# Attention projections and P·V in 64-row tiles of TensorE, PSUM evacuations first in the vector engine's order, and the quantized tokens transposed by DMA

**Trace summary.** The page is one execution under the profiler, slowest core; times in us unless marked ns, Lnnn a source line. Parts: engine busy times, 40 slices in busy tenths (PEclk is TensorE's granted clock), DMA queues, the critical chain, the costliest instruction groups (busy, mean ns, idle before and its releaser), DMA issues.

```text
span 1125.6 us, 28290 instructions; the slowest of 8 cores (1120.3 to 1125.6 us)
## 1 busy us (share of the span) xinstructions
PE 1059.7 (94%) x9138; PEld 555.4 (49%) x9138; DVE 847.7 (75%) x1311; ACT 815.0 (72%) x1142; POOL 239.6 (21%) x262
## 2 busy tenths in 40 slices
PE   2799999999999999999879999899999999999998
PEld 1455565555565555555544444444444444444443
DVE  5648888898848888888616878777777777778766
ACT  3789999899999999999995666466666665557100
POOL 3400000000000000000120222343424332432684
PEclk9999999999999999999999999999999999999999
DMA  8777668676626868666662554484444544453362
GB/s 221 204 130 183 179 185 210 181 201 186 185 50 177 197 171 199 194 189 201 150 152 85 158 181 146 147 241 114 149 142 149 152 149 150 144 152 110 111 188 93
DMA packets 84059, 183.05 MB, mean 163 GB/s; under 512 B 24816, under 2 KB 28944, under 8 KB 83920
## 3 DMA queue, kind: packets, MB, share of 16 engines
q1 hardware_dynamic: 79248, 172.52, 52.4%
q0 software_dynamic: 4240, 8.69, 5.7%
q10 hardware_dynamic: 432, 0.04, 0.0%
HBM read 164.44 MB, written 25.17 MB: 168 GB/s over the span
## 4 chain that ended last, share of the span: by engine, by line
PE 78%; ACT 8%; DVE 6%; issue 5%; DMA 2%; POOL 1%; SPq 0%; DVEq 0%; ACTq 0%; POOLq 0%
PE psC L930 17%; PE psA L948 16%; PE psS L514 11%; PE psV L531 8%; ACT probs L417 6%; PE psQ L470 5%; PE psQ L461 5%; PE psQ L477 5%; PE psA L916 5%; PE psC L948 2%; DMA xhead<-x 1%; DVE amw L1095 1%; PE psQ L489 1%; PE psQ L483 1%; PE psS L445 1%
## 5 line engine op out<-in xcount | busy, mean ns | idle before, releaser
L417 ACT ACTIVATE probs<-psS 128x1024 bf16<-128x1024 f32 x512 | 497.5, 1031 | 34.3 <-PE psS L514 21.4
L930 PE MATMUL psC<-xqT,w1q_sb 128*128 128x512 bf16 x1024 | 241.0, 379 | 0.0
L948 PE MATMUL psA<-w2q_sb,hq 128*128 128x512 fp8e4 x896 | 212.6, 379 | 8.2 <-DVE hq L1121 8.1
L834 POOL TENSOR_TENSOR h_act<-h_act,shb_sb 128x512 f32<-128x512 f32 x128 | 165.6, 1298 | 228.2 <-DVE hq L1121 197.6
L531 PEld LDWEIGHTS psV<-v_sb,probs 128*128 128x128 bf16 x4096 | 179.7, 97 | 63.8 <-issue 18.2
L514 PE MATMUL psS<-qT,kroll 64*128 64x512 bf16 x1024 | 199.6, 385 | 10.9 <-ACT probs L417 9.7
L531 PE MATMUL psV<-v_sb,probs 128*128 128x65 bf16 x4096 | 200.6, 194 | 1.4 <-ACT probs L417 0.7
L930 PEld LDWEIGHTS psC<-xqT,w1q_sb 128*128 128x128 fp8e4 x1024 | 98.6, 98 | 114.8
L1079 DVE SCALAR_TENSOR_TENSOR u_sb<-psC,cws,u_sb 128x511 f32<-128x511 f32 x128 | 95.8, 749 | 76.9 <-ACT u_sb L859 56.5
L948 PEld LDWEIGHTS psA<-w2q_sb,hq 128*128 128x128 bf16 x896 | 86.9, 98 | 116.0 <-issue 13.5
L853 ACT ACTIVATE u_sb<-psC,edge,cws 128x1 f32<-128x1 f32 x96 | 33.8, 352 | 126.9 <-PE psC L930 126.9
(11 more groups left out here) (105 smaller groups left out, 994.3 us busy)
## 6 DMA issues: line engine op xcount, KB each, us to landing
strm<-w_t SPq DMA_DIRECT2D x128, 512.0 KB, 5.3
w2q_sb<-w2q_stage SPq DMA_DIRECT2D x112, 256.0 KB, 2.7
w1q_sb<-w1q_stage SPq DMA_DIRECT2D x64, 256.0 KB, 3.1
xhead<-x SPq DMA_DIRECT2D x16, 512.0 KB, 7.7
strm<-x SPq DMA_DIRECT2D x16, 512.0 KB, 5.2
xarea<-x SPq DMA_DIRECT2D x16, 512.0 KB, 5.8
res_stage<-xarea SPq DMA_DIRECT2D x16, 512.0 KB, 3.4
xarea<-res_stage SPq DMA_DIRECT2D x16, 512.0 KB, 6.0
```

The lines of the kernel that those rows point to most:

```text
L417: s.activation(out=probs[:, (i % NP) * 1024:(i % NP + 1) * 1024], in_=psS[:, b * 1024:(b + 1) * 1024], func=AF.Exp, scale=0.125, bias=-B0) ...
L834: g.tensor_tensor(h_unit(r), h_unit(r), shb_unit(r), OP.mult).then_inc(sem("f_qa"), 1)
L930: mm = t.matmul(mbank(g), w1q_sb[:, o + cc * 256:o + cc * 256 + 128], xqTv[:, cc, tb * 512:tb * 512 + 512], start=(cc == 0), stop=(cc == N ...
L948: return t.matmul(gbank(k, j), hq[:, o:o + 128], w2q_sb[:, w:w + 512], start=(jc == 0), stop=(jc == NJC - 1))
```

**Timings so far.**

| what | value |
|---|---|
| time, median of 3 | 1125.65 us (1125.26 to 1128.76) |
| the profiled execution: its time, and the span of its slowest core | 1127.57 us, 1125.6 us |
| spans of the 8 cores | 1120.3 to 1125.6 us |
| busy share of the span: PE, DVE, ACT | 94%, 75%, 72% |
| from 60 to 560 us (attention): PE, DVE, ACT busy, of 500 us | 490.11, 404.18, 467.30 us |
| granted TensorE clock, mean of the eight cores | 0.994 to 0.997 |

**Task.**

```python
def reference(x, ...):                      # x: 8 x 2048 x 1024, f32
    xn = layernorm(x)
    return x + attn(xn) + ffn(xn)

def attn(x):                                # 16 heads of 64
    q, k, v = (x @ w.T + b for each), split into heads
    scores = einsum('bthd,bshd->bhts', q, k) * 64 ** -0.5
    scores = where(x[:, :, 0] != 0, scores, -inf)   # key mask
    return (softmax(scores) @ v) @ wo.T + wo_b

def ffn(x):                                 # 1024 -> 4096 -> 1024
    h = bit_linear(x, w1)                   # x to 8-bit steps per token, w to -1, 0, 1 by its mean
    h = silu(depthwise_conv1d(h, conv_w, conv_b))   # 3 taps along the tokens
    return bit_linear(h, w2)
```

**Modification.** The projections of q, k and v in the stream, the context transposes and P·V are all cut into matmuls that contract over 64 rows, as the scores already do, so that the stream uses one tiling of the array from end to end (until the last four steps). Each step has two phases around P·V; in a phase the two psQ banks work on opposite row halves, and they swap halves from phase to phase. P·V of a step is cut into two turns, run in two successive steps: in one turn head 0 uses one row half of the keys and head 1 the other, in the next turn the reverse. Where the halves of a bank change, PE waits until its own earlier writes have landed. The v projections of the later heads are made for two token tiles at a time. A new placement fills each step up to a fixed estimate of PE time (925 ns, 1115 ns where deadlines ask for it) and gives a psQ bank back four half steps after its last piece. In DVE's order the evacuations now stand ahead of the stream's tasks. The quantized tokens are no longer transposed on PE and copied by DVE: the sync queue (SP) issues 128 DMA transposes of 128x128 bf16, one or two behind each load of the stream, and 4 of the 16 token tiles move behind the weight sums. The probabilities have 7 buffers in place of 5.

```diff
-NP = 5
+NP = 7
...
+    strm_items, n_x = [], 0
+    for kind, tiles in (("w", 12), ("z", 4)):
+        for ch in range(NW):
+            strm_items.append((kind, ch))
+            if (ch + 4) * tiles // NW > (ch + 3) * tiles // NW:
+                strm_items.append(("x", n_x))
+                n_x += 1
+        if kind == "w":
+            strm_items += [("m", 0), ("gap", 0)]
+    assert n_x == NT
+    part_us = {"w": [1.2], "x": [0.8, 1.2, 0.4, 1.6], "m": [0.3], "gap": [10.0],
+               "z": [0.7, 0.7, 0.7]}
+    evac_us = {"k": 0.65, "q": 0.65, "v": 0.85, "t": 0.65, "m": 1.0}
+    norm_us, step_us = 1.1, 0.92
+
+    n_half = {"k": 8, "q": 8, "v": 16, "t": 1, "m": 1}
+    half_ns = {"k": 216, "q": 216, "v": 109, "t": 118, "m": 60}
+    scores_ns, pv_ns = 216, 123
+    EVAC_HALF_STEPS = 4
+    FULL = NSTEP - 4
+    pv_turn = {}
+
+    pv_at = {i: [] for i in range(HS, NSTEP + 1)}
+    for g in range(HS - 1, NSTEP):
+        if g >= FULL:
+            pv_at[g + 1].append((g, None))
+            continue
+        first = g + 1
+        if g >= NT and g % NT < 4:
+            first = g - g % NT + 4
+        pv_turn[g] = first % 2
+        for i in (first, first + 1):
+            pv_at[i].append((g, i % 2))
+    pv_groups, pv_done, pv_before, piece_turn = HS - 1, {g: g + 1 for g in range(HS - 1)}, {}, {}
+    for i in range(HS, NSTEP + 1):
+        pv_before[i], piece_turn[i] = pv_groups, pv_groups % 2
+        pv_at[i].sort(key=lambda e: e[0])
+        pv_groups += 1 if pv_at[i] else 0
+        for g, turn in pv_at[i]:
+            pv_done[g] = pv_groups
+
+    earliest, latest = {}, {}
     for it in range(NIT):
...
+    for quarter in range(1, 4):
+        for pair in range(NT // 2):
+            job = ("v", pair, quarter)
+            earliest[job], latest[job] = HS + 1, quarter * 128 + 2 * pair - 2
...
+    def place_jobs(limit_ns):
+        pieces = {i: ([], []) for i in range(NSTEP)}
+        wait_list = sorted(earliest, key=lambda jb: latest[jb])
+        free_at, cur, left, misses = [2 * HS + 4] * 2, [None, None], [None, None], []
         for step in range(HS, NSTEP):
...
+            room = limit_ns[step] - scores_ns - pv_ns * len(pv_at[step]) + 8
+            for b in range(2):
+                ready = [jb for jb in wait_list if earliest[jb] <= step]
+                if cur[b] is None and free_at[b] <= 2 * step + 1 and ready:
+                    cur[b] = ready[0]
+                    left[b] = [n_half[cur[b][0]]] * 2
+                    bank[cur[b]] = b
+                    wait_list.remove(cur[b])
+            used = [[0, 0], [0, 0]]
+            lanes = ([], [])
+            for b in sorted((b for b in range(2) if cur[b]), key=lambda b: latest[cur[b]]):
+                job = cur[b]
+                cost, total = half_ns[job[0]], n_half[job[0]]
+                while True:
+                    options = []
+                    for phase in range(2 if pv_at[step] else 1):
+                        half = (piece_turn[step] + b + phase) % 2
+                        if left[b][half] and 2 * step + phase >= free_at[b]:
+                            length = max(used[phase][b] + cost, used[phase][1 - b])
+                            length += max(used[1 - phase])
+                            if length <= room:
+                                options.append((length, -left[b][half], phase, half))
+                    if not options:
+                        break
+                    _, _, phase, half = min(options)
+                    lanes[phase].append((used[phase][b], half, job, total - left[b][half]))
+                    used[phase][b] += cost
+                    left[b][half] -= 1
+                if not any(left[b]):
+                    if step > latest[job]:
+                        misses.append(latest[job])
+                    phase = 1 if any(e[2] == job for e in lanes[1]) else 0
+                    n = max(n for n, e in enumerate(lanes[phase]) if e[2] == job)
+                    lanes[phase][n] += ("last",)
+                    cur[b], free_at[b] = None, 2 * step + phase + EVAC_HALF_STEPS
+            for phase in range(2):
+                pieces[step][phase].extend((e[2], e[1], e[3], len(e) == 5)
+                                           for e in sorted(lanes[phase], key=lambda e: e[:2]))
+        misses += [latest[jb] for jb in wait_list]
+        return pieces, misses
...
+    def place_evenly():
+        limit_ns = [925] * NSTEP
+        while True:
+            pieces, misses = place_jobs(limit_ns)
+            if not misses:
+                return pieces
+            i = max(i for i in range(HS, min(misses) + 1) if limit_ns[i] == 925)
+            limit_ns[i] = 1115
 
...
+        def x_transpose(ti, c):
+            q.wait_ge(sem("xq_w"), ti + 1)
+            o = (ti % 2) * 1024 + c * 128
+            q.dma_start(out=xqTv[:, c, ti * 128:(ti + 1) * 128], in_=qbuf[:, o:o + 128],
+                        transpose=True).then_inc(sem("xq_t"), 16)
...
+                to_transpose += [(loads[n - 4][1], c) for c in range(NCH)]
+            now = 2 if len(to_transpose) > 5 else 1
+            for ti, c in to_transpose[:now]:
+                x_transpose(ti, c)
+            to_transpose = to_transpose[now:]
...
-                s.wait_ge(sem("p_pv"), i - NP + 1)
+                s.wait_ge(sem("p_pv"), pv_done[i - NP])
...
+        def job_ready(job):
             kind, a, b = job
-            if p == 0 and prev_in_bank[job] is not None:
+            if prev_in_bank[job] is not None:
...
+                return t.matmul(ps, wqk[rows, o:o + 128], xnTv[rows, p, b * 512:(b + 1) * 512],
+                                start=start, stop=stop)
...
+            if b == 0:
+                ti, c, ps = a, p, ps[:, 0:256]
+            else:
+                ti, c = 2 * a + p % 2, p // 2
+                ps = ps[:, (p % 2) * 256:(p % 2 + 1) * 256]
+            o = b * 2048 + c * 256
+            return t.matmul(ps, xnTv[rows, c, ti * 128:(ti + 1) * 128], wv_sb[rows, o:o + 256],
+                            start=start, stop=stop, skip_group_check=True)
...
+        def half_piece(job, half, p, last):
+            kind, a, b = job
+            ps = slot(job)
+            first = first_half[job] == (half, p)
+            if first:
+                job_ready(job)
+            rows = slice(64 * half, 64 * half + 64)
+            if kind in "kqv":
+                mm = project(job, p, rows, first, last)
+            elif kind == "m":
+                mm = t.matmul(ps[:, 0:2], ones128[rows, :], tiny[rows, 2:4],
+                              start=first, stop=last)
+            else:
                 for j in range(4):
-                    mm = t.matmul(ps[:, j * 128:(j + 1) * 128], cnv[:, a % 2, j, :], identb[:],
+                    o = j * 128 + 64 * half
+                    mm = t.matmul(ps[:, o:o + 64], cnv[rows, a % 2, j, :], identb[rows, rows],
                                   start=True, stop=True)
...
+            if last:
                 mm.then_inc(sem("pq_pe"), 1)
+            return mm
...
+        def pv_mm(g, hh, qt, rows, start):
+            it, kc = divmod(g, NT)
+            o = (g % NP) * 1024 + hh * 512 + qt * 128
+            return t.matmul(psV[:, hh * 512 + qt * 65:hh * 512 + (qt + 1) * 65],
+                            probs[rows, o:o + 128], v_v[rows, kc, 2 * (it // NQB) + hh, :],
+                            start=start, stop=(kc == NT - 1), skip_group_check=True)
...
+        def pv_half(g, turn):
+            first = pv_turn[g] == turn
+            if first:
+                pv_ready(g)
+            for qt in range(4):
+                for hh in range(2):
+                    r = (hh + turn) % 2
+                    mm = pv_mm(g, hh, qt, slice(64 * r, 64 * r + 64),
+                               first and g % NT == 0 and qt == 0)
+            return mm
+
+        def pv_group(i):
+            t.wait_ge(sem("p_pv"), pv_before[i])
+            for g, turn in pv_at[i]:
+                mm = pv(g) if turn is None else pv_half(g, turn)
             mm.then_inc(sem("p_pv"), 1)
+
+        written = [None, None]
+
+        def piece_phase(i, phase):
+            turn = (piece_turn[i] + phase) % 2
+            pieces = step_pieces[i][phase]
+            if not pieces:
+                return
+            if written[1 - turn] is not None:
+                name, count = written[1 - turn]
+                t.wait_ge(sem(name), count)
+                written[1 - turn] = None
+            for job, half, p, last in pieces:
+                mm = half_piece(job, half, p, last)
+            if phase == 1:
+                written[turn] = ("p_s", i + 3)
+            elif pieces[-1][3]:
+                written[turn] = ("pq_pe", jidx[pieces[-1][0]] + 1)
+            else:
+                mm.then_inc(sem("pq_h"), 1)
+                written[turn] = ("pq_h", inc("pq_h"))
 
...
-            for job, p in step_pieces[i]:
-                piece(job, p)
-            for g in pv_at[i]:
```

(144 more changed lines are left out.)

66 lines of the change are left out of this document (21 added, 45 removed).

**After the run.** New time over old: 1.0845, so slower.

The change made the kernel slower: 1222.2 us (median of 4, 1218.6 to 1227.5) against 1126.9 us (1125.3 to 1128.8), a ratio of 1.0845 with a 95% interval of 1.0823 to 1.0866. That is 95 us more, where 32 us less were forecast. The profiled execution took 1227.5 us, its slowest core spans 1225.9 us, the eight cores 1204.0 to 1225.9 us.

What follows compares the result with a forecast made beforehand. PE set the pace in attention, with ACT to bind after the change at 0.985 to 0.99 us a step. 1125.7 - 32 + 1 gave about 1095 us, range 1085 to 1112.

Steps and rivals of the forecast that it cites:

- 32 us less: Attention stream: saving over 474 steps, each falling from 1.055 to 0.987 us.
- The rival that the prediction named: P·V cut by rows: at 0.042 us per half matmul, 16 take 0.68 us; kernel about 1175 us, slower 0.10.
- 0.2 saved: PE in each attention step: one tiling throughout removes some 0.2 us, about 0.1 each at the scores and P·V.
- The step of the prediction that failed: Attention stream: PE's step falls to about 0.85 us, below ACT's 0.975, so ACT binds at 0.985 to 0.99.
- The terms of the sum: Whole kernel: 1125.7 us, less 32 in attention, plus 1, gives about 1095 us.
- The saving at the scores: Two scores side by side hold PE 0.32 us, about 0.1 more than 0.225 for one projection matmul; one tiling removes it.
- At P·V about 0.1 us a step: Eight 65-column matmuls take 0.34 us, where 520 columns at the projection's rate take 0.23; one tiling saves the difference.
- The reading behind it: Scores and P·V on PE: the extra 0.1 us at each is the price of changing between 64-row and 128-row tiles.
- The step before was taken as 1.055 us: Attention before the change: 500 us over 474 exponentials gives 1.055 us a step, against ACT's 0.975.

**Why the prediction was wrong.**

**The main cause.** The changed kernel runs PE's queue dry. Its attention stretch has 1.75 times as many PE instructions (23,750 records against 13,590; weight loads, matmuls and semaphore waits). They arrive by DMA in blocks of 256, beside the bulk loads of the stream. Call the number of records that PE has begun when a block lands, less 256 times the block's number, the block's place; PE stops when it reaches place 443 and the block isn't there. In the kernel before PE used 27 records per us, and the latest block landed at place 419. After the change PE ran at 46 to 47 per us outside its gaps, blocks landed at 385 to 406 in the median, and 17 to 27 times a core PE stood still for up to 4 us until a block came, 40 to 60 us in all. The two factors were each taken away alone. With the bulk loads of the stream cut to an eighth ("thin loads") and PE's program untouched, the changed kernel took 1153.6 us and not 1222.2, while the same cut changed the kernel before by nothing (1127.7 us). With half of P·V's half matmuls left out, and no DMA transposes, under full loads ("half of P·V"), no stop was left and the kernel took 1150.2 us; it also has less work to do, so its time is no measure of a complete kernel. So about 69 of the 95 us are the late instructions with what follows them, and with thin loads 5 to 11 us of stops were still in.

The Trainium skill, Runtime: NRT & Kernel Launch, Instruction fetch mechanics, says that the sequencer fetches its stream in 16 KiB blocks of 256 instructions through a DMA queue of its own while it executes, and that the cost is mostly hidden, because instructions issue more slowly than blocks come. The trace agrees on the blocks (121 packets of 16 KB) and not on the hiding: here it holds at 27 records per us beside 177 GB/s and fails at 39 on average (46 to 47 outside the gaps) beside 153 GB/s.

**How the stock and the delay fit.** A packet of the instruction queue began no earlier than about place 165 in the traces before and after. From place 170 to the landing took, over all cores in attention, 4.5 us in the median before and 6.9 us at the 90th percentile; after the change 5.5 and 8.4; with thin loads 3.9 and 5.4. The 273 records from 170 to 443 last 10 us at 27 per us, and about 6 us at 45 to 47. That is an estimate from those counts: before, even a slow block comes in time; after, the median block just does and the slow ones don't; with thin loads nearly all do. The average rate isn't all of it. Each group of 16 steps has two steps with 83 and 87 records instead of about 50, in which P·V of the first four key tiles, held back until the output of the group before is out of PSUM, is worked off, and 70 of the 166 stops on the eight cores fall in the two steps behind them.

**The clock.** After a stop PE ran for a while at the lower of its two levels, 1.2 GHz: 49 to 92 us of the kernel's attention per core, against 0 to 7 before and 10 to 21 with thin loads. Steps that overlap such a stretch were together 27 to 58 us longer than 0.975 us each (3 to 11 with thin loads); some of these steps hold the stop itself, so this is not added to the stops. That the stops cause the low clock isn't shown as a whole: the kernel with half of P·V was at the lower level for 38 to 70 us a core with no stop, and its steps there were only 3 to 17 us longer in sum. What the low clock alone costs the changed kernel was not taken apart.

**The rival that the prediction named was right in its direction, not in its mechanism or size.** It said that twice the instructions would cost more time for each, 0.042 us for a half matmul, and named 1175 us with a chance of 0.10 for slower; the kernel took 47 us more than that. (By its own terms, 0.34 us added and 0.2 saved, the step would grow by 0.14 us and not 0.1; over 474 steps that is 66 us and not some 50.) A half matmul took far less: 0.015 us. The price wasn't paid at each instruction but where the block with the next ones hadn't landed. The step of the prediction that failed is "PE's step falls to about 0.85 us, below ACT's 0.975, so ACT binds: with small gaps I take 0.985 to 0.99 us a step". It priced PE's work and took it as given that instructions are there; the mean step of attention became 1.19 to 1.23 us, with 40 to 60 us of stops in it. Nothing in it looked at the instruction queue of the page before, which had the row (80 blocks, 1.31 MB).

**The terms of the sum.** The saving at the scores was there: 0.32 us became 0.21. At P·V about 0.1 us a step was forecast. The reading behind it holds: of the kernel before, 16 whole matmuls in a row take 0.59 us, so eight more cost 0.25 and not 0.34; and with P·V in halves alone put into the kernel before, its 16 half matmuls take 0.25. But in the changed kernel the next matmul after P·V mostly begins at 0.33: it is a piece in psQ, behind a wait for PE's own writes that the change puts there. So most of this saving went again; that the wait takes these 0.08 us isn't shown. The step before was taken as 1.055 us, from a stretch that holds the slow start of attention; between the 21st and the last exponential it was 1.03, so ACT's pace of 0.975 could give 26 us at most and not 32.

**Where that gain went.** In the changed kernel the median step does take 0.976 to 0.990 us, ACT's pace, as forecast (1.000 before; all from the starts of the exponentials, from those of the score matmuls 1.01 to 1.03 after and 1.03 to 1.08 before). But a kernel at ACT's pace can't make up a long step. With thin loads the steps' excess over 0.975 us still sums to 47 to 54 us (25 to 29 before). The lumps of held-back P·V are one visible part: the sixth step of each group of 16 takes 1.25 us on average, and 31 groups of them are 8 us. PE's waits for DVE to empty a bank of psQ came to 7 us on the core looked at, so the evacuations are not it. The rest is spread over many steps and wasn't taken apart. Putting DVE's order or the placement back alone was not tried.

**Which part of the change.** P·V in halves, put alone into the kernel before, took it to 1178.3 us: about half of the 95 us. It has stops of the same kind (4 to 19 us a core), and some 20 us more come from the steps in which the held-back P·V is worked off, which that kernel took over with the halves. The DMA transposes are not the cause: without them the kernel took 1223.7 us, with a memset in their stead that put the start of attention back by about 11 us, so they may cost some 10 us. P·V whole again in the changed kernel, with the shorter hold of the kernel before, removed every stop but left 1192.4 us, because its median step takes 1.105 us: it changes the tiling twice a step and keeps the projections in halves, which only pay where both banks work at once. That run suggests that the parts can't be judged one by one, and that here the projections in halves were worth having only if P·V doesn't change the tiling; it was the only run of that kind.

**What to carry to other kernels.**

Cutting matmuls into smaller ones costs instructions, and instructions arrive by DMA: before doing it, divide PE's instructions by the time of the stretch, and compare with a stretch of the same program that is known to run, beside the same bulk traffic. Look at the fullest steps too, not only at the average: here many stops stood behind two steps with 83 and 87 records. A gap of 1 to 4 us marked "issue", in the middle of a run of matmuls with no wait, that ends a little over 1 us after a packet of the instruction queue, was an empty instruction queue here; thin out the loads for one run to confirm it. And where the next engine is only some 5% behind the one that binds (0.975 against 1.03 us a step), the gain of the whole change is at most that 5% of the stretch, against which every uneven step counts.

**What the runs showed of the hardware that was not expected.**

- PE stopped each time at the same count, 443 records past 256 times the number of the block that it lacked (187 past a multiple of 256), and started again 1.2 to 1.7 us after that block's packet ended (0.9 in one case of 166). The packet itself took about 1.0 us in the median.
- 16 matmuls of 64 rows and 65 columns in opposite row halves took 0.25 us where the next scores followed at once, and 40 took 0.61, so 0.015 us each. Eight of 128 rows took 0.34 us between matmuls of the other tiling, 16 took 0.59.
- Cutting the bulk loads changed a kernel that issues 27 PE records per us by nothing (from 177 to 50 GB/s, ratio 0.9993), and one that issues 39 by 69 us (from 153 to 54 GB/s).
- A kernel with no stop for instructions was at 1.2 GHz for 38 to 70 us of its attention per core, against 49 to 92 us in the one with 17 to 27 stops.
- A memset of 128x16384 bf16 on GpSimd took 13.8 us, and the 21st exponential began about 11 us later with it.
